# Deeper software pipelining of a block loop, and a projection on halves of TensorE's rows, in a recommendation tower

### What is the reference?

```python
# B = 512 samples, 26 rows of 64, E = 128, PROJ = 32
x = layer_norm(dense_t @ Wd.T, gd, bd)
y = layer_norm(einsum('bnd,ed->bne', e, Ws), gs, bs)      # e: gathered rows, per-row norm over E
y = layer_norm(swap(einsum('bne,pn->bep', y, Wsi)), gsi, bsi)   # norm over the 32
T = concat([x[:, None], swap(y)], axis=1)                 # 33 vectors of 128 for each sample
Z = einsum('bnd,bmd->bnm', T, T)[:, TRIL_I, TRIL_J]       # 528 pair products
z = layer_norm(Z @ Wl.T, gl, bl)[:, :384]
h = relu(concat([z, r_dense_t]) @ W_top1 + b_top1)
y = relu(h @ W_top2 + b_top2) @ W_top3
```

### What does the change do?

- `spread_rows` of a block is done one period later, right after `turn` of the next block; `project` follows in the same period, and `pair` a further period later.
- `project` takes both halves of a block at once. The weights of half h lie in rows 64h to 64h+63, and each half's multiply uses those 64 rows of TensorE alone. The bias, which had the other 64 rows, is now a multiply of its own (float32r, 64 rows, 512 columns) into the same bank before it, and its operands are split in a high and a low part ahead of the loop. ScalarE's copy of the spread block is one of 128 partitions where it was two of 64.
- The loop ends with period 15. What is left of tiles 2 and 3 stands behind it in an order written out by hand; `layer2` of tile 2 stands between `wide` and `turn_z` of tile 3 and has a bank of its own.
- `keep_clock` issues multiplies whose products nobody reads. They now stand also ahead of the loop and in periods 0, 3 and 4, and in the tail in other places.
- `wide` does chunk 0 in one period and chunks 1 to 4 in the next; `layer1` is no longer cut by `spread_rows`. ScalarE and VectorE follow the new order.

```diff
             def project(g, h) -> project(g)
...
-                pe.wait_ge(s_spr, n + 1)
-                if g:
-                    pe.wait_ge(s_terms, n - 1)
-                pe.matmul(proj_ps[h][:], proj_w[:, h, :], spr[:, g % 2, h, :], start=True, stop=True)\
-                  .then_inc(s_proj, 1)
+                for h in range(HALVES):
+                    a = slice(h * D, (h + 1) * D)
+                    if g == LAST:
+                        pe.wait_ge((s_prod, s_z_n)[h], (BLOCKS_ALL, TILES - 1)[h])
+                    elif g:
+                        pe.wait_ge(s_terms, HALVES * (g - 1) + h + 1)
+                    pe.matmul(proj_bank(g, h)[:], bias_w[a, :], bias_v[a, :], start=True, stop=False, tile_position=(h * D, 0))
+                pe.wait_ge(s_spr, g + 1)
+                for h in range(HALVES):
+                    a = slice(h * D, (h + 1) * D)
+                    pe.matmul(proj_bank(g, h)[:], proj_w[a, :], spr[a, g % 2, :], start=False, stop=True,
+                              tile_position=(h * D, 0)).then_inc(s_proj, 1)
...
-            def keep_clock(columns):
-                pe.wait_ge(s_prod, BLOCKS_ALL)
-                for n in columns:
-                    pe.matmul(gram_ps[:, 0:n], ident, wl[:, 0, 0:n], start=True, stop=True)
+            def keep_clock(n, bank=proj_ps[0]):
+                for _ in range(n):
+                    pe.matmul(bank[:, 0:2 * P], ident, con[:, 0:2 * P], start=True, stop=True)
...
-            for p in PERIODS:                    # BLOCKS_ALL + 5 periods
-                turn(p); project(p - 1, 0); gram_rows(p); turn_feats(...); turn_z(...); project(p - 1, 1)
-                ...
-                wide(p - 5: 0, 1); wide(p - 6: 3, 4); layer1(p - 7: 0, 1); layer2(p - 8)
-                spread_rows(p); wide(p - 5: 2); layer1(p - 7: 2); pair(p - 1)
+            keep_clock(7, gram_ps)
+            for p in range(BLOCKS_ALL):
+                turn(p); spread_rows(p - 1); gram_rows(p); pair(p - 2); project(p - 1)
+                turn_feats(...); turn_z(...)
+                ...
+                wide(p - 5: 0); wide(p - 6: 1, 2, 3, 4)
+                if p < LAST: layer1(p - 7: 0, 1, 2)
+                layer2(p - 8)
+                if p in (0, 3, 4):
+                    pe.wait_ge(s_prod, p + 1)
+                    keep_clock((5, 0, 0, 4, 2)[p], gram_ps)
+            spread_rows(LAST)
+            layer1(TILES - 2, (0,))
+            project(LAST)
+            pair(LAST - 1)
+            layer1(TILES - 2, (1, 2))
+            pe.wait_ge(s_terms, HALVES * LAST)
+            keep_clock(2)
+            pair(LAST)
+            keep_clock(3)
+            turn_feats(TILES - 1, 0)
+            keep_clock(1)
+            wide(TILES - 1, (0, 1))
+            turn_feats(TILES - 1, 1)
+            wide(TILES - 1, (2, 3, 4))
+            layer2_bias(TILES - 2)
+            layer2(TILES - 2)
+            keep_clock(1)
+            turn_z(TILES - 1)
+            keep_clock(1)
+            layer1(TILES - 1, (0, 1, 2))
+            layer2_bias(TILES - 1)
+            layer2(TILES - 1)
...
             def copy_spread(g):
-                for h in range(HALVES):
-                    a = slice(h * D, (h + 1) * D)
-                    act.copy(spr[a, g % 2, h, :], spread_ps[a, :]).then_inc(s_spr, 1)
+                act.copy(spr[:, g % 2, :], spread_ps[:]).then_inc(s_spr, 1)
```

More of the change, by code:

```diff
@@ L11 @@
 F32 = mybir.dt.float32
+F32R = mybir.dt.float32r
 I32 = mybir.dt.int32
@@ L86, with build @@
 CON, CONS = columns([("ident", P), ("centre", P), ("pick_i", 5 * PROJ), ("pick_j", 5 * PROJ), ("is_x", CHUNKS),
-                     ("not_x", 5), ("spread", int(SPREAD_AT[-1])), ("sum_rows", CHUNKS)])
-def build(nc, table, ids, dense, consts, vecs, bs_rows, wd_t, ws2, wsi_rep, wl_t, w1_t, w2_t, top_rep, out):
+                     ("not_x", 5), ("spread", int(SPREAD_AT[-1])), ("sum_rows", CHUNKS),
+                     ("high_w", 1), ("low_w", 1), ("high_v", 1), ("low_v", 1)])
+def build(nc, table, ids, dense, consts, vecs, bs_rep, wd_t, ws2, wsi_rep, wl_t, w1_t, w2_t, top_rep, out):
     with ExitStack() as ctx:
@@ L111, in build @@
         gram = sb("gram", [P, P])
-        proj_w = sb("proj_w", [P, HALVES, E])
-        sum_row = sb("sum_row", [P, PROJ])
+        proj_w = sb("proj_w", [P, E])
+        bs_sb = sb("bs_sb", [P, E])
+        bs_high = sb("bs_high", [P, E], F32R)
+        bs_low = sb("bs_low", [P, E])
+        bs_part = sb("bs_part", [P, E])
+        bias_w = sb("bias_w", [P, E], F32R)
+        sum_high = sb("sum_high", [P, PROJ], F32R)
+        sum_low = sb("sum_low", [P, PROJ])
+        sum_part = sb("sum_part", [P, PROJ])
+        sum_parts = sb("sum_parts", [P, PROJ])
+        bias_v = sb("bias_v", [P, COLS], F32R)
         wsi_raw = sb("wsi_raw", [P, GATHERS, PROJ])
@@ L152, in build @@
         emb_n = sb("emb_n", [P, 2, GATHERS, HALVES * D])
-        spr = sb("spr", [P, 2, HALVES, COLS])
+        spr = sb("spr", [P, 2, COLS])
         sq = sb("sq", [E, MB, PROJ])
@@ L224, in build @@
         BLOCKS_ALL = TILES * BLOCKS
-        PERIODS = range(BLOCKS_ALL + 5)
+        LAST = BLOCKS_ALL - 1
         def blocks(n):
@@ L231, in tiles, with proj_bank, h2_bank @@
             return range(n // BLOCKS, n // BLOCKS + 1) if n % BLOCKS == 0 and 0 <= n < BLOCKS_ALL else ()
+        def proj_bank(g, h):
+            return (gram_ps, wide_ps)[h] if g == LAST else proj_ps[h]
+        def h2_bank(t):
+            return proj_ps[1] if t == TILES - 2 else wide_ps
         block = ctx.enter_context(nc.Block())
@@ L308, in _ @@
             pe.wait_ge(s_dense, 16 * TILES)
-            pe.wait_ge(s_proj_w, HALVES)
+            pe.wait_ge(s_proj_w, 1)
             for t in range(TILES):
@@ L344, in sum_x @@
                 pe.wait_ge(s_xt, 1)
-                pe.wait_ge(s_sum_row, 1)
+                pe.wait_ge(s_sum_low, 1)
                 for t in range(TILES):
@@ L348, in sum_x, with aux_weights @@
                 last.then_inc(s_xs_ps, 1)
[L350 to L355, removed]
+            def aux_weights(chunks):
+                if 0 in chunks:
+                    pe.wait_ge(s_wl, 16 * CHUNKS)
+                    pe.wait_ge(s_aux_w, 3)
+                    pe.wait_ge(s_xt, 1)
+                for k in chunks:
                     last = pe.matmul(wide_ps[:], aux_w[:, k, :], wl[:, k, :], start=(k == 0),
                                      stop=(k == CHUNKS - 1))
-                last.then_inc(s_wl_aux_ps, 1)
+                if CHUNKS - 1 in chunks:
+                    last.then_inc(s_wl_aux_ps, 1)
             def turn(g):
@@ L390, in spread_rows @@
                 if g:
-                    pe.wait_ge(s_spr, HALVES * g)
+                    pe.wait_ge(s_spr, g)
                 mine = [k for k, s in enumerate(SPREADS) if s[0] == j]
@@ L398, in spread_rows, with project @@
                 last.then_inc(s_spread_ps, 1)
[L400 to L404, removed]
+            def project(g):
+                if g == 0:
+                    pe.wait_ge(s_bias_w, 1)
+                    pe.wait_ge(s_shift, 1)
                     pe.wait_ge(s_x_n, TILES)
-                n = HALVES * g + h
-                pe.wait_ge(s_spr, n + 1)
-                if g:
-                    pe.wait_ge(s_terms, n - 1)
-                pe.matmul(proj_ps[h][:], proj_w[:, h, :], spr[:, g % 2, h, :], start=True, stop=True)\
-                  .then_inc(s_proj, 1)
+                    pe.wait_ge(s_dt, TILES // 2)
+                for h in range(HALVES):
[10 more added lines that the diff above has]
+                              tile_position=(h * D, 0)).then_inc(s_proj, 1)
             def pair(g):
@@ L452, in wide @@
                             pe.wait_ge(s_wl_aux, len(SUM_CHUNKS))
+                        elif t == TILES - 1:
+                            pe.wait_ge(s_terms, HALVES * BLOCKS_ALL)
                         else:
@@ L491, in layer2_bias @@
                     pe.wait_ge(s_w2, 16 * H1 // P)
-                pe.wait_ge(s_z_n, t + 1)
-                pe.matmul(wide_ps[:, 0:H2], ones[0:1, :], top[0:1, 0, :], start=True, stop=False)
+                if t == TILES - 2:
+                    pe.wait_ge(s_terms, HALVES * LAST)
+                else:
+                    pe.wait_ge(s_z_n, t + 1)
+                pe.matmul(h2_bank(t)[:, 0:H2], ones[0:1, :], top[0:1, 0, :], start=True, stop=False)
             def layer2(t):
@@ L498, in layer2 @@
                     pe.wait_ge(s_h1, H1 // P * t + k + 1)
-                    last = pe.matmul(wide_ps[:, 0:H2], h1_t[:, k, :], w2[:, k, :], start=False, stop=(k == H1 // P - 1))
+                    last = pe.matmul(h2_bank(t)[:, 0:H2], h1_t[:, k, :], w2[:, k, :], start=False, stop=(k == H1 // P - 1))
                 last.then_inc(s_h2_ps, 1)
-            for p in PERIODS:
-                for g in blocks(p):
-                    turn(g)
+            keep_clock(7, gram_ps)
+            for p in range(BLOCKS_ALL):
+                turn(p)
```

(133 more changed lines are left out.)

21 lines of the change are left out of this document (7 added, 14 removed).

### What did one profiled run look like?

The page is one execution under the profiler, slowest core; times in us unless marked ns, Lnnn a source line. Parts: engine busy times, 40 slices in busy tenths (PEclk is TensorE's granted clock), DMA queues, the critical chain, the costliest instruction groups (busy, mean ns, idle before and its releaser), DMA issues.

```text
span 176.5 us, 4356 instructions
## 1 busy us (share of the span) xinstructions
PE 152.9 (87%) x1667; PEld 99.9 (57%) x1667; DVE 105.5 (60%) x267; ACT 96.4 (55%) x242; POOL 101.6 (58%) x116
## 2 busy tenths in 40 slices
PE   0586789999898898989998989899989889998993
PEld 0385466564546464667654647767545558554472
DVE  0566876545866929593968294759663867460221
ACT  3354466646857754847366548574665584522230
POOL 6777777777777777777777777777774000000000
PEclk9999999999999999999999999999999999999999
DMA  4954545433311111111111111111111000000000
GB/s 95 245 129 118 145 103 134 106 109 90 103 33 23 33 23 29 27 29 27 24 34 24 30 26 30 26 30 22 33 23 26 0 2 6 0 4 0 0 0 0
DMA packets 8948, 8.56 MB, mean 48 GB/s; under 512 B 3936, under 2 KB 5856, under 8 KB 8928
## 3 DMA queue, kind: packets, MB, share of 16 engines
q0 software_dynamic: 3328, 3.41, 10.8%
q1 hardware_dynamic: 5600, 4.88, 10.3%
HBM read 8.28 MB, written 0.00 MB: 47 GB/s over the span
## 4 chain that ended last, share of the span: by engine, by line
PE 42%; POOL 18%; issue 13%; DVE 13%; ACT 10%; DMA 3%; ACTq 0%; DVEq 0%
POOL emb L287 18%; PE bank L410 9%; PE bank L395 7%; PE bank L482 5%; PE bank L423 5%; PE bank L455 4%; PE bank L380 4%; ACT sq L657 4%; DVE var_p L876 3%; PE bank L369 2%; PE bank L499 2%; DVE emb_n L866 2%; ACT spr L624 2%; PE bank L463 2%; DMA emb<-in_table,idx 2%
## 5 line engine op out<-in xcount | busy, mean ns | idle before, releaser
L287 POOL DMA_INDIRECT emb<-in_table,idx x104 | 99.7, 959 | 32.3 <-issue 31.4
L876 DVE TENSOR_REDUCE var_p<-sq 128x16 f32<-128x512 f32 x32 | 21.8, 682 | 32.1 <-ACT sq L657 32.1
L410 PE MATMUL bank<-spr,proj_w 128*128 128x512 f32 x64 | 32.7, 595 | 0.0
L624 ACT COPY spr<-bank 64x512 f32<-64x512 f32 x32 | 18.6, 580 | 23.0 <-PE bank L395 22.6
L395 PEld LDWEIGHTS bank<-spread,emb_n 128*128 128x128 f32 x128 | 19.1, 190 | 13.7 <-DVE emb_n L866 13.2
L657 ACT ACTIVATE sq<-bank 128x512 f32<-128x512 f32 x32 | 19.1, 596 | 13.3 <-PE bank L410 13.0
L395 PE MATMUL bank<-spread,emb_n 128*128 128x192 f32 (+4 forms) x128 | 21.3, 310 | 4.6 <-DVE emb_n L866 4.6
L895 DVE TENSOR_TENSOR terms<-bank,rstd_p 128x512 f32<-128x512 f32 x32 | 20.6, 686 | 0.5
L455 PE MATMUL bank<-wl_g,feats_t 128*128 128x512 f32 x40 | 19.3, 600 | 0.6 <-ACT feats_t L692 0.5
L380 PEld LDWEIGHTS bank<-gram,emb_t 128*128 128x128 f32 x104 | 12.9, 191 | 12.2 <-ACT emb_t L615 12.2
L380 PE MATMUL bank<-gram,emb_t 128*128 128x128 f32 x104 | 15.5, 287 | 1.1 <-ACT emb_t L615 1.1
(11 more groups left out here) (107 smaller groups left out, 178.1 us busy)
## 6 DMA issues: line engine op xcount, KB each, us to landing
emb<-in_table,idx POOLq DMA_INDIRECT x104, 2.5
w<-in_w_t SPq DMA_DIRECT2D x5, 256.0 KB, 2.7
wl<-in_wl_t SPq DMA_DIRECT2D x5, 256.0 KB, 2.7
dense_sb<-in_dense SPq DMA_DIRECT2D x4, 128.0 KB, 3.1
w<-in_w_t SPq DMA_DIRECT2D x4, 128.0 KB, 2.1
top<-in_top_rep SPq DMA_DIRECT2D x1, 256.0 KB
wsi_raw<-in_wsi_rep SPq DMA_DIRECT2D x1, 208.0 KB, 3.9
con<-in_consts SPq DMA_DIRECT2D x1, 205.5 KB, 3.9
```

The lines of the kernel that those rows point to most:

```text
L287: pool.indirect_dma_start(emb[:, t, i, h * D:(h + 1) * D], None, table, bass.IndirectOffsetOnAxis(ap=idx[:, at:at + 1], axis=0),).then_inc ...
L410: pe.matmul(proj_ps[h][:], proj_w[:, h, :], spr[:, g % 2, h, :], start=True, stop=True)\
L624: act.copy(spr[a, g % 2, h, :], spread_ps[a, :]).then_inc(s_spr, 1)
L876: dve.tensor_reduce(var_p[:, a], sq[:, a, :], AX.X, ALU.add).then_inc(s_var_p, 1)
```

### What were the times without the change?

| what | value |
|---|---|
| time, median of 3 | 179.81 us (178.35 to 180.28) |
| time of the profiled execution | 178.33 us |
| its span | 176.5 us |
| TensorE (PE) busy | 152.9 us, 87% |
| GpSimd (POOL) busy | 101.6 us, 58% |
| VectorE (DVE) busy | 105.5 us, 60% |
| ScalarE (ACT) busy | 96.4 us, 55% |

### What was predicted before the run?

Gathers every 1.26 us and TensorE, 4.6 us behind them at the last block, were taken to bound the kernel. The sum was 179.8 - 3.6 (loop) - 1.5 (end) = 174.7 us, range 171.0 to 178.5 us.

### Did it help?

Faster: a run takes 3.9% less time than it did.

The changed kernel takes 172.58 us in the median of 4 executions (171.10 to 172.77), the kernel before 179.30 us (178.35 to 180.28) beside it. The ratio is 0.9607, 95% interval 0.9528 to 0.9686. The profiled executions have spans of 170.7 us and 176.5 us, so 5.8 us of the difference can be followed in the two traces.

The account below looks back on a forecast made before the run.

Parts of the forecast that it names:

- take those waits off, and then TensorE follows the gathers: In the loop: moving the spreading one period from the row norm removes its waits, 4.6 us in all; TensorE then follows gathers.
- nothing to 0.6 us a period: Projection in the loop: now 2.04 us, on overlapping halves about 1.0 to 1.5 us, bias products giving about half back.
- The loop's 3.6 us: Loop up to the last turn: expected gain from removed waits and projection on halves together, capped by gathers at 4.6 us.
- the way to a slower kernel: If the projection's halves do not overlap: about 186 us; slower by over 1% was given chance 0.08.
- The 0.4 us a period: Without overlap in the loop: projection keeps 2.0 us, gains two bias products up to 0.5 us each; 16 periods grow so.
- The end's 1.5 us: Last turn to last pairs, 15.25 us: spreading adds 1.3 us; layer1 piece, half projection (1 us), copy (0.6 us) leave.
- What follows the last pairs: The stretch from the last pairs to the kernel's end: keeps its work and length, so no gain counted.
- The forecast's 5.1 us: Whole kernel: the total forecast gain, 3.6 us in the loop and 1.5 us at the end, from 179.8 us.

### Why was the prediction right, and where it was not?

The prediction was 174.7 us, faster; measured were 172.58 us. The direction and the frame held: the gathers as the floor under the loop, TensorE 4.6 us behind them at the last block of the kernel before, and a shorter way from the last turn to the last pairs. Two of its steps did not hold as put: that the later spreading alone lets TensorE follow the gathers, and the size of the gain at the end.

**The main cause of the measured time.** In the loop TensorE now keeps the pace of the gathers, and the end is 2.4 us shorter; the first takes two parts of the change together. Before, the chain through the row norm set 8.45 us a block. Moving the spreading one period later takes this chain out, but alone it left the kernel at 0.9991 of the time before, since TensorE's own work with its other, smaller waits was nearly as long (8.26 us a block, 7.7 us of it busy) and the end grew longer. The projection on halves shortens that work by 0.5 us a block, but alone it made the kernel slower, 1.0079 (1.0031 to 1.0127) with the projection ahead of the gram and 1.1190 with it behind: TensorE was busy 3.8 us less in the first of these and waited more. With both, a block takes 8.04 us and the ratio is 0.9774. That is the pace of the gathers: in the kernel before, the fifth block's rows landed at 44.69 + 2.87 = 47.56 us and the last at 136.0 us, (136.0 - 47.56) / 11 = 8.04 us a block, and with both parts TensorE turns a block within 0.1 us of its rows (taken to land 2.5 us after their last gather is issued) at six of the blocks nine to fifteen, where in the kernel before it fell 4.5 us behind. The written-out order at the end brings the rest, to 0.9607. With the later spreading and that order, and the projection on full rows, the ratio is 0.9815: beside the later spreading, either of the other two parts brings about half of the gain. The written-out order without the later spreading was not run.

**The later spreading should "take those waits off, and then TensorE follows the gathers".** This step failed in its second half. The waits went, from 4.6 us to 0.3 us. But with the later spreading and the full-row projection the last turn still came at 140.03 us, against 140.57 us before; with the halves besides, and nothing else, it came at 136.53 us. What a removed wait is worth is bounded by the next limit, here TensorE's own work. The forecast let the halves bring anything from nothing to 0.6 us a period and expected the 3.6 us either way; in fact the loop's gain hangs on the 0.5 us that they bring.

**The loop's 3.6 us.** Measured 3.0 us, with the last turn at 137.56 us. TensorE is 1.0 us behind the last rows, just what the forecast left it (4.6 - 3.6). The missing 0.6 us are the gathers': the last was issued at 134.1 us in this execution, at 133.5 us in the kernel before, and between 133.1 and 133.9 us in the other traces.

**The projection, "nothing to 0.6 us a period".** Measured 0.53 us between two kernels that differ in the projection alone: 1.82 us from its start to the next work on full rows, 1.29 us on halves with the bias products. The halves overlap in full, four instructions of 64 rows in 1.02 us against 1.98 us for four of 128 rows, each still 588 ns long. So the way to a slower kernel that the forecast named, halves that do not overlap and 186 us, did not come. The 0.4 us a period in that way does not follow from its own terms, two bias products of up to 0.5 us each. The Trainium skill, "TensorE: Matmul & The Clock Gate", Part 3, says that multiplies on different groups of rows run at once and that a pack takes about as long as one of them; this trace agrees, with those 1.02 us. The Trainium skill, "TensorEngine Tiling (Array Packing)", Key Properties, says that a change of the tiling mode drains TensorE; here the four instructions of 64 rows hand over to 128-row work 141.73 - 140.78 = 0.95 us after their start, and two full-row ones in the kernel before 141.92 - 140.95 = 0.97 us after theirs, so no such cost shows.

**The end's 1.5 us.** This term was mis-sized: the way from the last turn to the last pairs shrank by 2.4 us, from 15.25 to 12.88 us. The runs split it. With the loop's order run on to the end that way takes 15.90 us and with the written-out order 12.88 us, so the order is worth 3.0 us; the halves are worth 1.2 us (14.09 us with full rows and the written-out order). Against these, the later spreading lengthens the way: alone, with the loop's order, it took 16.92 us where it was 15.25 us. The forecast missed that without the new order all of `layer1` of tile 2 would stand ahead of the last spreading. It also took one piece of `layer1` to leave that place, where the kernel before has two there, and a wait (start us, length us, what):

```profile
140.95 1.02 PE L410 MATMUL bank<-spr,proj_w 128*128 128x512 f32 x2
141.92 0.94 PE L380 MATMUL bank<-gram,emb_t 128*128 128x128 f32 x6
...
143.90 1.07 PE L482 MATMUL bank<-z_t,w 128*128 128x128 f32 x8
145.82 1.16 PE L482 MATMUL bank<-z_t,w 128*128 128x128 f32 x8 [0.85 <-ACT z_t L699]
146.82 1.31 PE L395 MATMUL bank<-spread,emb_n 128*128 128x64 f32 x8
```

These take 146.82 - 143.90 = 2.9 us; in the changed kernel all of `layer1` stands behind the last spreading. The `pair` of block 13, which comes into the path (0.7 us), and `layer2` of tile 2, which leaves it (2.5 us, from 151.56 to 154.01 us before), are not in the sum either.

**What follows the last pairs.** Forecast unchanged, measured 0.4 us shorter. `layer2` of tile 2 stands now at 158.98 us, where TensorE waits for the statistics of the last tile and where unread products stood before.

**The unread products in early waits** do not stand in the forecast, and nothing is what they brought: without them the ratio is 0.9553 (0.9475 to 0.9631), which cannot be told from 0.9607. They do hold the granted clock: without them TensorE waits 2.7 us for rows and the clock is 0.58 from 49 to 53 us. But the rows set the pace there, and the last turn comes no later.

The forecast's 5.1 us against 5.8 us in the traces and 6.7 us in the medians is thus a loop 0.6 us too good and an end 1.3 us too poor (2.4 + 0.4 against 1.5). That the two errors offset each other in part is luck. The remaining 0.9 us lie outside the two traces: the profiled execution of the kernel before took 178.33 us, its median is 179.30 us.

### What carries over to other kernels?

Where limits lie within some 5% of each other (8.45 us a block for a chain of waits, 8.26 us for the engine's own work with its smaller waits, 8.04 us for the gathers), removing one alone can bring nothing or less; list the next limit beside each before pricing a change, and test them together. Deepening a pipeline can lengthen its end: here by 1.7 us, and writing the last periods out by hand took 3.0 us off again. Look also at what a piece of work covers: what stands between a step and the step that needs another engine's copy of its result can hide that copy. With the halves of the projection between the two, TensorE waited 1.6 us in all for the copy of the turned rows, and with nothing between them 11.6 us.

### What was not expected of the hardware?

- Two float32r products of 64 rows and 512 columns on the two halves of the rows take 0.34 us from their start to the next multiply (140.44 to 140.78 us); two float32 instructions of 512 columns on full rows took half of 1.92 us.
- In the kernel without the early unread products TensorE was busy for 2.29 us between 44 and 49 us, and the granted clock was 0.58 from 49 to 53 us; in the kernel before, which has no such products either, it was busy for 4.15 us between 44 and 49 us, and the clock stayed at 1.00. A fall of the clock by almost half for 4 us left no trace in the time.
